# Linear attention and a top-2 mixture of experts: bias rows summed once, and another order of the last VectorE work

## What was changed

`b2_rows` holds the output bias of the shared expert (row 0) and of the 8 experts (rows 1 to 8), and `bob` the bias of the attention's output. The sum of row 0 and `bob` was added to the base of every closing and late tile (16 additions of 128x512). Now it is added once to the 8 experts' rows, in one addition of 128x2048; since a row's two gate weights sum to 1, each row gets it once. Both additions stand behind the hidden parts of the first expert tile instead of ahead of them. In the closing stage the wait for all scatters stands behind the second closing tile's hidden parts, SyncE loads the next tile's rows ahead of the store of y, and at the end the last late tile is weighed and stored ahead of the last y rows.

```diff
--- before.py
+++ after.py
@@ -231,7 +231,7 @@
         xt_turn = sem("tile_T_free")
         up_ps, h_d, h_hi, h_lo = sem("up_product"), sem("silu_done"), sem("hidden_hi_done"), sem("hidden_lo_done")
         y_ps, y_ev, y_st = sem("down_product"), sem("down_evacuated"), sem2("y_stored")
-        bs_in, bs_d = sem2("base_rows_in"), sem("base_added")
+        bs_in = sem2("base_rows_in")
         dec_d, ids_d, sc_st = sem("list_decode_step"), sem2("scatter_rows_done"), sem("rows_scattered")
         yg_in, cb, cb_d = sem2("expert_rows_in_even") + sem2("expert_rows_in_odd"), sem("combine_step"), sem("combined")
         lt_in, lt, lt_d, lt_st = sem2("late_base_in"), sem("late_step"), sem("late_combined"), sem2("late_stored")
@@ -384,9 +384,9 @@
                 sp.wait_ge(lt_d, g * 2 + (u + 3))
                 sp.dma_start(shared(out_s, g, u), stage[:, u, 0:2 * C]).then_inc(lt_st[u], 16)
             def closing(g, u, rows_ahead=True):
-                closing_out(g, u)
                 if rows_ahead:
                     closing_rows(g + 1 + u, 1 - u)
+                closing_out(g, u)
                 base_load(g + 1, u)
                 late_out(g, u)
                 sp.wait_ge(lt_st[u], g * 16 + 16)
@@ -399,8 +399,8 @@
             closing(N1 // 2 - 2, 1, rows_ahead=False)
             closing_out(N1 // 2 - 1, 0)
             late_out(N1 // 2 - 1, 0)
+            late_out(N1 // 2 - 1, 1)
             closing_out(N1 // 2 - 1, 1)
-            late_out(N1 // 2 - 1, 1)
 
             for u in range(2):
                 sp.wait_ge(y_st[u], (N1 + 1) * 16)
@@ -1161,10 +1161,13 @@
             chunks(N1 - 1)
             shared_out(N1 - 2, 0, N1 // 2 - 1)
             shared_out(N1 - 1, 1, N1 // 2 - 1)
+            h_parts(N1, 0)
             dve.wait_ge(b2_in, 32)
-            V.tensor_tensor(b2b[:, 0, :], b2b[:, 0, :], bob, ALU.add).then_inc(bsum_done, 1)
+            V.tensor_tensor(bob, bob, b2b[:, 0, :], ALU.add).then_inc(bsum_done, 1)
             dve.wait_ge(bsum_done, 1)
-            h_parts(N1, 0)
+            V.tensor_tensor(b2b[:, 1:E + 1, :], b2b[:, 1:E + 1, :],
+                            bob.rearrange("p (a c) -> p a c", a=1).to_broadcast([P, E, C]), ALU.add).then_inc(bsum_done, 1)
+            dve.wait_ge(bsum_done, 2)
 
             def expert_tile(j, q, ahead=h_parts, first=False):
                 ahead(j + (N1 + 1), 1 - q)
@@ -1204,21 +1207,18 @@
 
             def halves(rows):
                 return rows.rearrange("p (h c) -> p h c", h=2)
-            shared_b2 = b2b[:, 0:1, :].to_broadcast([P, 2, C])
 
             def late_tile(g, u):
 
                 i = g * 2 + u
                 dve.wait_ge(lt_in[u], g * 16 + 16)
                 late = stage[:, u, 0:2 * C]
-                V.tensor_tensor(halves(late), halves(late), shared_b2, ALU.add).then_inc(lt, 1)
-                dve.wait_ge(lt, i * 2 + 1)
                 dve.wait_ge(yg_in[2 * u + 1], g * 16 + 16)
                 weigh(late, u, 1, i * 4, 0).then_inc(lt, 1)
-                dve.wait_ge(lt, i * 2 + 2)
+                dve.wait_ge(lt, i + 1)
                 weigh(late, u, 1, i * 4, 1).then_inc(lt_d, 1)
 
-            def closing_tile(g, u):
+            def closing_weigh(g, u):
 
                 q = 1 - u
                 i = g * 2 + u
@@ -1227,13 +1227,17 @@
                 weigh(base_c[:, q, :], u, 0, i * 4 + 4 * N1, 0).then_inc(cb, 1)
                 dve.wait_ge(cb, i + 1)
                 weigh(base_c[:, q, :], u, 0, i * 4 + 4 * N1, 1).then_inc(cb_d, 1)
-                dve.wait_ge(cb_d, i + 3)
-                V.tensor_tensor(halves(base_c[:, q, :]), halves(base_c[:, q, :]), shared_b2, ALU.add).then_inc(bs_d, 1)
-                dve.wait_ge(bs_d, i + 1)
+
+            def closing_y(g, u):
+                q = 1 - u
+                dve.wait_ge(cb_d, g * 2 + u + 3)
                 dve.wait_ge(y_st[q], g * 16 + (N1 // 2 + 1) * 16)
                 y_rows(g * 2 + (N2 + u), q, halves(base_c[:, q, :]))
+            def closing_tile(g, u):
+                closing_weigh(g, u)
+                closing_y(g, u)
+            h_parts(N2 + 1, 0)
             dve.wait_ge(sc_st, COLS * 16)
-            h_parts(N2 + 1, 0)
             closing_tile(0, 0)
             with dve.Fori(0, N1 // 2 - 1) as g:
                 late_tile(g, 0)
@@ -1243,8 +1247,9 @@
                 h_parts(g * 2 + (N2 + 3), 0)
                 closing_tile(g + 1, 0)
             late_tile(N1 // 2 - 1, 0)
-            closing_tile(N1 // 2 - 1, 1)
+            closing_weigh(N1 // 2 - 1, 1)
             late_tile(N1 // 2 - 1, 1)
+            closing_y(N1 // 2 - 1, 1)
 
 
         @block.tensor
```

## The program it belongs to

```python
def attention(x):                       # 8 batches of 512 rows, 256 columns
    q, k, v = split(x @ W_qkv.T); q = relu(q) + EPS; k = relu(k) + EPS
    kv = einsum("bnd,bne->bde", k, v)
    z = 1.0 / (einsum("bnd,bd->bn", q, k.sum(axis=1)) + EPS)
    return einsum("bnd,bde,bn->bne", q, kv, z) @ W_out.T + b_out

def ffn(xf):
    gates = softmax(relu(xf @ Wr1 + br1) @ Wr2 + br2)
    tg, ti = top_k(gates, 2); tg = softmax(tg / 2)          # the two weights sum to 1
    out = silu(xf @ Ws1 + bs1) @ Ws2 + bs2                  # shared expert
    for e in range(8):
        h = silu(xf @ We1[e] + be1[e]) @ We2[e] + be2[e]
        out = out + sum(tg * (ti == e))[:, None] * h
    return out

xn = layernorm(x)
x = x + attention(xn) + ffn(xn)
```

## The kernel as it stood

| what | value |
|---|---|
| median of 3 runs | 720.36 us (719.64 to 723.13) |
| the profiled execution | 721.28 us |
| its span | 719.2 us |
| TensorE busy | 691.7 us (96%) |
| VectorE busy | 380.9 us (53%) |
| ScalarE busy | 397.2 us (55%) |
| GpSimd busy | 212.4 us (30%) |
| chain that ended last | TensorE 80%, VectorE 10%, DMA 5% |

### Its profile

One profiled execution on the slowest core, in us unless ns is written; L12 is line 12 of the kernel. 1 busy time (PEld: TensorE's weight loads), 2 busy tenths in 40 slices (PEclk: granted clock), 3 DMA queues, 4 the chain that ended last, 5 costly groups with the idle time before them and its releaser, 6 DMA issues.

```text
span 719.2 us, 19928 instructions
## 1 busy us (share of the span) xinstructions
PE 691.7 (96%) x6436; PEld 599.4 (83%) x6437; DVE 380.9 (53%) x743; ACT 397.2 (55%) x823; POOL 212.4 (30%) x313
## 2 busy tenths in 40 slices
PE   6999999989897899999999999999999999999996
PEld 5777777778786788888888888888888888888885
DVE  6788887668999433323332332333233222248787
ACT  4777767577764364554554455455445544555541
POOL 3000000010000535445444544544445344121110
PEclk9999999999999899999999999999999999999998
DMA  8467765484455533323222222322323123348764
GB/s 267 150 220 229 257 211 207 170 260 132 160 175 176 169 75 76 77 66 80 76 70 80 78 76 66 80 78 68 80 73 81 46 68 68 99 141 268 237 201 146
DMA packets 75303, 95.96 MB, mean 133 GB/s; under 512 B 43936, under 2 KB 52256, under 8 KB 75136
## 3 DMA queue, kind: packets, MB, share of 16 engines
q1 hardware_dynamic: 62784, 55.57, 26.1%
q0 software_dynamic: 12480, 39.86, 17.9%
HBM read 57.91 MB, written 28.18 MB: 120 GB/s over the span
## 4 chain that ended last, share of the span: by engine, by line
PE 80%; DVE 10%; DMA 5%; ACT 2%; issue 2%; SPq 0%; DVEq 0%; POOLq 0%; ACTq 0%
PE bank L1436 32%; PE bank L1401 30%; DMA weight_stage<-in_wts 3%; PE bank L1412 3%; PE bank L1289 3%; PE bank L1330 2%; DVE expert_weights L774 2%; PE bank L1307 2%; PE bank L1281 2%; PE bank L1269 1%; PE bank L1319 1%; ACT expert_weights L557 1%; PE bank L1275 1%; DMA router_w_f<-in_wr 1%; DVE weight_stage L1200 1%
## 5 line engine op out<-in xcount | busy, mean ns | idle before, releaser
L1436 PE MATMUL bank<-expert_weights,hidden_parts 128*128 (+1 forms) x2472 | 280.5, 274 | 3.0 <-DVE hidden_parts L1065 2.8
L684 ACT ACTIVATE hidden<-bank,b_columns 128x256 f32<-128x256 f32 x384 | 160.7, 473 | 205.0 <-PE bank L1401 202.2
L1436 PEld LDWEIGHTS bank<-expert_weights,hidden_parts 128*128 128x128 f16 x2472 | 241.6, 98 | 33.5 <-DVE hidden_parts L1065 3.1
L1401 PE MATMUL bank<-tile_rows_T,expert_weights 128*128 128x256 f16 x2304 | 262.9, 275 | 5.7 <-ACT hidden L684 3.0
L1401 PEld LDWEIGHTS bank<-tile_rows_T,expert_weights 128*128 (+1 forms) x2304 | 226.5, 99 | 34.0 <-issue 6.4
L1065 DVE SCALAR_TENSOR_TENSOR hidden_parts<-hidden,hidden_parts 128x512 f16<-128x512 f32 x192 | 127.3, 689 | 165.5 <-ACT hidden_parts L689 161.5
L689 ACT ACTIVATE hidden_parts<-hidden 128x512 f16<-128x512 f32 x192 | 115.8, 631 | 0.0
L495 POOL DMA_INDIRECT expert_out_scratch<-y_rows,scatter_rows x64 | 72.4, 1131 | 53.7 <-POOL scatter_rows L491 53.7
L479 POOL DMA_INDIRECT tile_rows<-rows_scratch,gather_rows x64 | 66.3, 1036 | 38.7 <-POOL gather_rows L474 27.0
L1087 DVE SCALAR_TENSOR_TENSOR y_rows<-bank,b_rows 128x512 f32<-128x512 f32 x32 | 22.1, 691 | 84.2 <-PE bank L1436 81.6
L557 ACT ACTIVATE expert_weights<-weight_stage 128x1024 f32 (+1 forms) x38 | 39.8, 1056 | 27.7 <-DMA weight_stage<-in_wts 18.7
(11 more groups left out here) (179 smaller groups left out, 519.7 us busy)
## 6 DMA issues: line engine op xcount, KB each, us to landing
weight_stage<-in_wts POOLq DMA_DIRECT2D x20, 512.0 KB, 4.8
weight_stage<-in_wts SPq DMA_DIRECT2D x16, 512.0 KB, 4.3
expert_weights<-in_x SPq DMA_DIRECT2D x15, 512.0 KB, 5.5
rows_scratch<-normed_parts SPq DMA_DIRECT2D x8, 512.0 KB, 2.9
rows_T_scratch<-normed_T SPq DMA_DIRECT2D x8, 512.0 KB, 6.2
base_scratch<-expert_weights SPq DMA_DIRECT2D x8, 512.0 KB, 4.4
tile_rows_T<-rows_T_scratch SPq DMA_DIRECT2D x16, 256.0 KB, 4.4
weight_stage<-base_scratch SPq DMA_DIRECT2D x16, 256.0 KB, 3.9
```

What stands on the lines that cost most here:

```text
L684: ins = A(hb[:, k, i * TILE:(i + 1) * TILE], bank[UP_B[k]][:, i * TILE:(i + 1) * TILE], ACT.Silu, bias=b1s[:, ds(eb + (2 * k + i), 1)], sc ...
L1401: ins = mm(bank[UP_B[k]][:, i * TILE:(i + 1) * TILE], Wt[:, ds(e4 + c, 1), a, col:col + P].rearrange("p a n -> p (a n)"), xt[:, q, 2 * m + ...
L1436: ins = mm(bank[Y_B[q]][:, h * C:(h + 1) * C], hs[:, q, a, i, h * P:(h + 1) * P], Wt[:, ds(e4 + (2 + i // 4), 1), m, i % 4 * C:(i % 4 + 1) ...
```

## A guess before measuring

TensorE was taken to run without a gap until 713.01 us, so only VectorE's queue after it counted: 2.0 us earlier, less 0.3 us for the stores, gives 1.7 us gain, 720.36 to 718.6 us, range 717.0 to 720.5.

## On the chip

Run time stayed within half a per cent, down by 0.32%.

| | kernel before | kernel changed |
|---|---|---|
| median of 20 runs | 721.39 us (718.1 to 723.13) | 718.56 us (716.37 to 720.37) |
| the profiled execution | 721.28 us | 716.79 us |
| its span | 719.2 us | 715.1 us |
| last down product ends | 713.01 us | 711.32 us |
| from there to the end of the span | 6.19 us | 3.78 us |

The ratio is 0.9968, with a 95% interval of 0.9956 to 0.998: by it the change saves 2.3 us (1.4 to 3.2), faster but within 0.5%.

A forecast was written before the change was run, and what follows sets the result against it.

The forecast's parts named there:

- The forecast of no difference over 0.5%: Whole kernel: time within 0.5% of before, chance 0.91; faster by over 0.5% had 0.05, slower 0.04.
- The step that the additions inside the closing stage are hidden: Closing stage: 16 VectorE additions of about 0.68 us go, 11 us busy time, nearly all hidden behind TensorE.
- The step that the large addition is free: Start of expert stage: the 2,048-column addition, estimated at 2.7 us, costs nothing inside a slack of 7 us.
- The delay of about 2 us: First expert tile: additions put ahead delay the hidden parts by about 2 us, inside a slack of 7 us.
- The size of the tail's gain: After TensorE's last product: VectorE's last y rows end 2.0 us earlier, less 0.3 us for the stores, 1.7 us gain.
- 2.0 us was put on VectorE's queue: Kernel's end: three sets of four weighings at 1.80 us from 708.53, last y rows end at 714.62 instead of 716.64.
- 0.3 us was given back: Kernel's end: the last two stores start 0.7 us apart and share the DMA engines, an estimated loss of 0.3 us.
- The step that the earlier row loads do nothing: Closing stage: SyncE's earlier row loads meet no TensorE wait, so they gain nothing.
- The strongest rival in the prediction: TensorE held up tenths of a microsecond per closing tile, 2 us at first expert tile: 724.5 us; slower had chance 0.04.

## Looking back

### Why the prediction was right, and which of its terms were not

The change has three parts, called here the fold (the bias added once to the experts' rows, 16 additions less), the order (at the end the last late tile is weighed and stored ahead of the last y rows) and the moves (SyncE loads the next closing tile's rows ahead of the store of y, the wait for all scatters and the bias addition stand later). The tail is the time from the end of TensorE's last down product to the end of the span.

**The time and the direction.** 718.6 us was predicted and 718.56 measured. That closeness is luck: the forecast was a gain of 1.7 us on 720.36, the median of three runs, while 20 runs of the kernel before have a median of 721.39 us. The start was 1.0 us too low and the gain, taken between the medians, 1.1 us too small, and the two cancel. By the ratio the gain was 2.3 us (0.9968, 0.9956 to 0.998, so 1.4 to 3.2 us), and 1.7 lies inside that; what shows the forecast gain too small is the tail. The forecast of no difference over 0.5% held.

**The main cause.** The gain is made behind TensorE's last down product. There the kernel before had a queue of VectorE work: the last y rows, an addition, four weighings, and then the store. From the end of that product to the end of the span it took 6.19 us; with the whole change it takes 3.78 us (3.77 in a second execution). These 2.4 us account for the measured gain of 2.3. Only the fold and the order together give it:

| what is in the kernel | tail, us | gain of the tail | ratio of times |
|---|---|---|---|
| nothing (before) | 6.19 | | 1 |
| moves alone | 6.18 | 0.0 | 1.0005 |
| order at the end alone | 6.03 | 0.2 | 0.9997 |
| fold alone | 5.07 | 1.1 | 0.9993 |
| fold and moves | 5.03 | 1.2 | 0.9976 |
| fold and order | 3.81 | 2.4 | 0.9971 |
| all three | 3.78, 3.77 | 2.4 | 0.9968, 0.9959 |

Each tail is that of one profiled execution. Each ratio is against the kernel before, run beside it; the three parts alone were run beside one set of it (median 720.21 us), the two pairs and the repeat of the whole change (0.9959) beside another (720.88 us). The interval of each part alone takes in 1, those of the pairs and of the whole lie below it, but neighbours overlap; that the full gain needs both fold and order rests on the tails. The fold alone gains nothing clear in time although its tail is 1.1 us shorter, since it also makes a wait, told below.

The order alone only puts the same queue in another sequence: VectorE reached the last y rows 2.8 us after the product had ended. The fold alone opens a gap, 1.24 us in which VectorE waits for the last product, and leaves four weighings (1.79 us) behind it. With both, the weighings fill that gap, and VectorE ends its last instruction 1.2 us behind the product instead of 3.6.

**The step that the additions inside the closing stage are hidden** was right. Some 11 us of additions went (16 of 0.68 us) and none of it showed between the second expert down product and the last ones: 431.84 us before, 431.86 after.

**The step that the large addition is free** was right. It was estimated at 2.7 us and took 2.29, and the hidden parts behind it were ready 7.7 us before the product that reads them. The delay of about 2 us that the prediction took from that slack did not come either: in the kernel before they were ready 7.5 us ahead (263.03 for 270.53), in the second execution of the changed kernel 7.5 us (263.18 for 270.67). The additions fill time in which VectorE waited for ScalarE's parts (1.40, 0.55 and 0.62 us among these hidden parts in the kernel before). The estimate scaled 512 columns by four; 256 columns took 0.42 us and 2,048 took 2.29, so a part of each instruction's time does not grow with the columns. The Trainium skill, "VectorE: DVE Perf Modes", in its section "The TRN2 errata", gives (N + 151) / 0.96 ns for an fp32 addition of N columns. Worked out for N = 2,048 that is an estimate of 2.29 us, and the trace agrees with its 2.29.

**The size of the tail's gain** was the term that was off: 1.7 us predicted, 2.4 measured. It has two parts. First, 2.0 us was put on VectorE's queue, and it was 2.4 (3.63 to 1.21 us behind the product): twelve weighings took 5.20 us (706.73 to 711.93), not three times the 1.80 us of a group of four, since a group's length holds the end of its last instruction, which overlaps the next; the rest is 0.1 us of earlier start and the overlap with the last y rows. Second, 0.3 us was given back because the last two stores come close together. No row stood behind that figure, and nothing had to be given back: the last one was issued at 712.56 us and the span ended 2.54 us later, against 716.67 to 719.2, 2.53 us, before. The Trainium skill, "DMA: Bandwidth & Descriptors", section "Anatomy of one DMA", puts about 2.0 us of each transfer that GpSimd issues on a fixed part, mostly the completion; the store of 256 KB here is SyncE's, and no run here splits its 2.5 us.

**The step that the earlier row loads do nothing** (SyncE issues the next tile's rows ahead of the store of y instead of behind it) was right for the kernel before and missed what the fold does to the loads. Made alone, this and the other moves changed nothing (1.0005, 0.9991 to 1.0019). But without them the fold makes a new wait. With the fold alone TensorE stood still for 1.16 us in the closing stage, and with fold and new order but SyncE's old order 0.48 us at the same product; the whole way to the last products took 1.3 and 0.8 us longer. None of the six profiled executions that had the new order of loads or lacked the fold showed the wait. How it comes about is in SyncE's queue. Its waits from 640 to 700 us, kernel before (who waited for whom: total us, times, longest us):

```profile
SPq L381 <- DVE y_rows L1087: 27.0, 6, 16.3
SPq L371 <- DMA out_dram<-weight_stage: 19.3, 5, 4.4
```

The fold alone:

```profile
SPq L371 <- DMA out_dram<-weight_stage: 27.5, 5, 7.1
SPq L381 <- DVE y_rows L1087: 21.8, 4, 15.2
```

The whole change:

```profile
SPq L371 <- DMA out_dram<-weight_stage: 21.9, 5, 4.8
SPq L381 <- DVE y_rows L1087: 17.5, 5, 7.6
```

In the first two the longest wait for y rows (16.3 and 15.2 us) is the first one. Without it SyncE waited 10.7 us for VectorE's y rows and 19.3 for the landing of the late store before, and 6.6 and 27.5 us with the fold alone: y rows come sooner, and the wait for the late store grows, up to 7.1 us instead of 4.4. The rows' load stands behind that wait and behind the store of y. The times from issue to landing of these row loads (minimum, median, maximum), in the kernel before, with the fold alone and with the whole change:

```profile
DMA to landing us min/median/max: 4.5/4.7/5.1
```

```profile
DMA to landing us min/median/max: 5.2/5.3/7.6
```

```profile
DMA to landing us min/median/max: 3.4/3.6/5.3
```

The wait is at the fifth closing tile's up product. The issue of its rows and that product, in the kernel before and in the changed one:

```profile
658.03 0.58 SPq L362 DMA_DIRECT2D tile_rows_T<-rows_T_scratch  x1
...
665.68 5.40 PE L1401 MATMUL bank<-tile_rows_T,expert_weights 128*128 128x256 f16 x48
```

```profile
654.28 0.58 SPq L362 DMA_DIRECT2D tile_rows_T<-rows_T_scratch  x1
...
664.00 5.40 PE L1406 MATMUL bank<-tile_rows_T,expert_weights 128*128 128x256 f16 x48
```

Before, the issue was 7.7 us ahead and no load took over 5.1. With the fold alone the rows were issued at 658.13 us, 6.4 us before TensorE wanted them (the product before started at 659.33 and holds TensorE for 5.24 us, so 664.57), and took 7.6. With fold and new order but SyncE's old order it was 6.2 us ahead (659.81 for 660.74 + 5.24 = 665.98), and the load took 6.7. With the rows first it is 9.7 us ahead. So the moves gain nothing by themselves and protect about 1 us of the fold's gain. This rests on the traces; the times with and without them (0.9959 against 0.9971, intervals 0.9944 to 0.9974 and 0.9954 to 0.9989) agree in size and don't settle it. Which of the two closing-stage moves removes the wait wasn't separated, though only SyncE's order touches these loads.

Why the load itself took 7.6 us with the fold alone, and not at most 5.1, stays open. The traces do not show more traffic while it ran: from 658 to 666 us the core's DMA engines moved 1.73 MB at 217 GB/s, and in the kernel before, from 658 to 663 us, 1.67 MB at 333 GB/s. What differs is what stands around it: GpSimd issued its 512 KB load of expert rows 0.6 us ahead of the row load (657.55 us), and before 2.5 us behind it (660.49 us). No run tested whether that does it, and in the changed kernel it is 0.7 us ahead too (653.63 for 654.28), where the row load took 5.3 us.

**The strongest rival in the prediction**, that TensorE would be held up in the closing tiles and at the first expert tile (724.5 us), did not come: the changed kernel took 718.56 us, and TensorE waited in none of the closing tiles. In the closing stage a wait of its kind exists, with another cause: it appears when the moves are left out.

**The profiled executions** differ by 1.7 us more than the tail, and that is not the change: the changed kernel's second profiled execution reached the second expert down product at 270.67 us, the first at 268.82, the kernel before at 270.53. In the late ones of these three TensorE's granted clock was 0.50 (1.2 GHz) for about 3 us after its wait for the first tile's rows; in the first it was 1.00 (2.4 GHz). Over all eight profiled executions that product started between 268.82 and 271.22 us. The clock is one source of that scatter; in three late ones it was full after this wait, and the delay had come up earlier, where all eight run the same instructions. The three early ones (268.82, 268.85 and 269.48 us) all have the fold, but two others with the fold came at 270.67 and 270.75, and the times leave the fold little to gain there: the whole change saves at most 3.2 us, and 2.4 of them are the tail.

### What to carry to other kernels

At the end of a kernel, list what each engine still does behind the last product and let the work that doesn't need that product go first; but first see that the engine has a gap ahead of the product, or the new order only shifts the queue. Work taken off an engine that isn't the bottleneck speeds up whoever waits for it: look at the queue of loads and stores behind it, and issue loads that the bottleneck engine needs ahead of stores that nobody waits for. Compare the parts of two traces between fixed points (here second expert product, last product, end), since the spans alone mixed 2.4 us of gain with 1.7 us of scatter.

### What the runs showed of the hardware

- Two stores of 256 KB issued 0.6 us apart by SyncE (late rows at 708.54 + 3.75 - 0.33 = 711.96, y rows at 712.56 us) ended the span no later behind the last issue (2.54 us) than two issued 2.4 us apart (2.53 us).
- VectorE could start on the last product 0.14 us behind its modelled end (713.37 against 713.23 us); in the kernel before, the 0.51 us between them was VectorE's own queue.
- Twelve weighings of 128x256 back to back took 5.20 us, 0.43 us each, where one is recorded as 0.48 us long (mean of 64): the recorded lengths overlap, so a sum of them is too high by a tenth.
- A row load of 256 KB took 3.4 to 7.6 us from issue to landing in the same part of the closing stage, over three kernels that move the same bytes; the slowest ran while the DMA engines moved less per us than before (217 against 333 GB/s). What stretched it is open.
